# Reordering the head of a decoder layer: key-weight rests, self-attention and three key projections

## What was changed

Four things are reordered; no operation is added or taken away. On the load queue the second context block goes ahead of the third and fourth key-weight load, and the first rows of self-attention ahead of its second columns. VectorE makes the first four key rests before it touches self-attention's first scores, and the second round of self-attention moves behind all eight rests; the first `norm_keys` moves ahead of the first `add_messages`. ScalarE's calls follow that order. TensorE projects `keys(0, 0)`, `keys(1, 0)` and `keys(0, 1)` in a row and only then turns the first probabilities.

```diff
--- before.py
+++ after.py
@@ -364,11 +364,13 @@
 
             load_cols(0)
             load_ctx(0)
-            for n in range(4):
-                load_kv(n)
+            load_kv(0)
+            load_kv(1)
             load_ctx(1)
+            load_kv(2)
+            load_kv(3)
+            load_rows(0)
             load_cols(1)
-            load_rows(0)
             for n in range(4, 8):
                 load_kv(n)
             one = lambda a: a.rearrange("(a d) -> a d", a=1)
@@ -697,15 +699,15 @@
             split_kv(0, 4)
             self_exp(0)
             split_kv(4, 6)
-            save_probs(0)
             square_keys(0, 0, 0)
             split_kv(6, 8)
-            self_exp(1)
             square_keys(1, 1, 0)
             square_keys(2, 0, 1)
+            save_probs(0)
+            self_exp(1)
+            square_keys(3, 1, 1)
             save_probs(1)
             self_exp(2)
-            square_keys(3, 1, 1)
             save_keys(0, 0)
             save_keys(0, 1)
             for i in range(2, B):
@@ -924,23 +926,23 @@
                                          op0=ALU.mult, op1=ALU.add).then_inc(s.a_added, 1)
 
             dve.wait_ge(s.consts, 1)
+            split_kv(0, 4)
             self_scores(0)
-            split_kv(0, 4)
+            split_kv(4, 6)
             self_probs(0)
-            split_kv(4, 6)
-            self_scores(1)
             split_kv(6, 8)
-            self_probs(1)
             dve.wait_ge(s.const_dma, 16 * N_CONST_DMA)
             dve.scalar_tensor_tensor(out=wqk[:], in0=qn_c[:], scalar=HEAD_SCALE, in1=kn_c[:],
                                      op0=ALU.mult, op1=ALU.mult).then_inc(s.wqk_done, 1)
             dve.tensor_scalar(gate_hl[:, :, 0, :], gate_raw[:], 1.0, None, ALU.mult).then_inc(s.gate_hi_done, 1)
             dve.wait_ge(s.gate_hi_done, 1)
             rest(gate_hl[:, :, 1, :], gate_raw[:], gate_hl[:, :, 0, :]).then_inc(s.gate_lo_done, 1)
+            self_scores(1)
             key_means(0)
+            self_probs(1)
+            norm_keys(0)
             add_messages(0)
             self_scores(2)
-            norm_keys(0)
             self_probs(2)
             key_means(1)
             add_messages(1)
@@ -1284,14 +1286,14 @@
             pe.wait_ge(s.consts, 1)
             self_scores(0)
             keys(0, 0)
+            keys(1, 0)
+            keys(0, 1)
             turn_probs(0)
             self_scores(1)
-            keys(1, 0)
-            keys(0, 1)
+            keys(1, 1)
             messages(0)
             turn_probs(1)
             self_scores(2)
-            keys(1, 1)
             messages(1)
             turn_keys(0, 0)
             turn_keys(0, 1)
```

## The program it belongs to

```python
# self-attention: at each of the 512 columns l, the 8 batch entries attend to one another
q = transpose(x, (2, 0, 1));  prob = softmax(q @ q.T / sqrt(128))     # per column l
x = layernorm(x + (x + transpose(prob @ q)))
# cross-attention: 32 heads of 128, keys and values shared by groups of 4
q = rmsnorm(heads(x @ wq.T));  k = rmsnorm(heads(ctx @ wk.T));  v = heads(ctx @ wv.T)
x = layernorm(x + softmax(q @ k.T / sqrt(128) + mask) @ v @ wo.T)
# two of three experts for each batch entry, chosen by a gate on its first token
x = layernorm(x + sum(top_val * expert(x)))
```

## The kernel as it stood

| | before |
|---|---|
| time, median of 3 runs | 781.35 us (779.53 to 782.66) |
| the profiled execution: its time, its span | 783.43 us, 781.7 us |
| TensorE busy | 748.2 us (96%) |
| VectorE, ScalarE, GpSimd busy | 530.9, 419.1, 365.4 us |
| TensorE busy in 0 to 10 / 10 to 20 / 20 to 30 / 30 to 40 us | 3.29 / 9.96 / 8.23 / 10.00 us |

### Profiler output for the unedited kernel

The page is one execution under the profiler, slowest core; times in us unless marked ns, Lnnn a source line. Parts: engine busy times, 40 slices in busy tenths (PEclk is TensorE's granted clock), DMA queues, the critical chain, the costliest instruction groups (busy, mean ns, idle before and its releaser), DMA issues. The chain is left out here.

```text
span 781.7 us, 12266 instructions
## 1 busy us (share of the span) xinstructions
PE 748.2 (96%) x3774; PEld 625.3 (80%) x3774; DVE 530.9 (68%) x1098; ACT 419.1 (54%) x1564; POOL 365.4 (47%) x331
## 2 busy tenths in 40 slices
PE   6999999799999999999999999999999699999996
PEld 5788788588888888888888888888888577778885
DVE  6776520567677777777777777777778874693636
ACT  4456233665666666666666665766656543323221
POOL 5453523526456456357357356365353649900101
PEclk9999999899999999999999999999999999999999
DMA  9542001223332333333333333333223233300101
GB/s 292 184 162 68 28 15 33 89 87 98 113 108 95 108 102 101 122 99 106 107 111 107 98 105 110 108 97 111 78 83 108 81 109 95 109 0 1 55 0 55
DMA packets 69249, 72.99 MB, mean 93 GB/s; under 512 B 8256, under 2 KB 43200, under 8 KB 69184
## 3 DMA queue, kind: packets, MB, share of 16 engines
q1 hardware_dynamic: 69184, 72.20, 29.6%
HBM read 53.30 MB, written 18.87 MB: 92 GB/s over the span
## 5 line engine op out<-in xcount | busy, mean ns | idle before, releaser
L498 POOL TENSOR_TENSOR q_rstd<-q_ms,neghalf 128x4 f32<-128x4 f32 x64 | 64.6, 1009 | 207.2 <-DVE q_ms L1011 207.2
L766 ACT ACTIVATE sx<-sx,neg_max 128x128 f32<-128x128 f32 x256 | 99.8, 391 | 54.9 <-DVE neg_max L1025 54.9
L650 ACT ACTIVATE at_hi<-bank 128x512 fp32r<-128x512 f32 x64 | 38.4, 600 | 97.5 <-PE bank L1211 97.4
L1020 DVE SCALAR_TENSOR_TENSOR sx<-bank,q_rstd,mask_sb 128x128 f32<-128x128 f32 x256 | 72.0, 343 | 4.6
L1368 PEld LDWEIGHTS bank<-k_t,q_t 128*128 128x128 f32 x512 | 66.8, 191 | 8.4 <-ACT q_t L650 3.6
L1390 PE MATMUL bank<-wo_hi_a,at_hi 128*128 128x512 f32 x176 | 72.7, 413 | 0.0
L1368 PE MATMUL bank<-k_t,q_t 128*128 128x128 f32 x512 | 67.5, 275 | 3.1 <-ACT q_t L650 3.1
L498 POOL TENSOR_TENSOR rstd<-ve,neghalf 128x1 f32<-128x1 f32 (+1 forms) x18 | 11.8, 654 | 124.0 <-DVE ve L980 118.3
L1349 PE MATMUL bank<-wq_hi_a,x_hi 128*128 128x512 f32 x176 | 69.4, 394 | 0.0
L1351 PE MATMUL bank<-wq_hi_a,x_lo 128*128 128x512 f32 x176 | 69.3, 394 | 0.0
L1350 PE MATMUL bank<-wq_lo_a,x_hi 128*128 128x512 f32 x176 | 69.2, 393 | 0.0
(11 more groups left out here) (188 smaller groups left out, 2124.3 us busy)
## 6 DMA issues: line engine op xcount, KB each, us to landing
p_dram<-p_b SPq DMA_DIRECT2D x64, 256.0 KB, 2.0
pt<-p_dram SPq DMA_DIRECT2D x256, 64.0 KB, 2.0
raw<-wq_t SPq DMA_DIRECT2D x32, 256.0 KB, 2.8
raw<-wo_t SPq DMA_DIRECT2D x32, 256.0 KB, 2.8
raw<-w SPq DMA_DIRECT2D x24, 256.0 KB, 2.7
cols<-x_cols SPq DMA_DIRECT2D x8, 256.0 KB, 3.1
ctx_raw<-ctx_t SPq DMA_DIRECT2D x8, 256.0 KB, 4.3
wk_raw<-wkv_t SPq DMA_DIRECT2D x8, 256.0 KB, 4.8
```

Of the source, the lines that this page charges most:

```text
L498: return pool.tensor_tensor(dst, src, neghalf[:, 0:n], ALU.pow)
L650: return act.activation(dst, src, ACT.Copy)
L766: ins = act.activation(sx[:, h, :], sx[:, h, :], ACT.Exp, bias=neg_max[:, h:h + 1], accum_out=esum[:, h:h + 1])
L1020: ins = dve.scalar_tensor_tensor(out=sx[:, h, :], in0=pb[0][:, bass.ts(h, P)], scalar=q_rstd[:, t % 2, h:h + 1], in1=mask_sb[:], op0=ALU.m ...
```

## Measured

New time over old: 1.0026, so close to no change.

The changed kernel took 783.48 us (median of 22 runs, 781.39 to 786.07), the kernel before 781.35 us (median of 22 runs, 778.95 to 785.05): ratio 1.0026, 95% interval 1.0013 to 1.0038. It is slower by a quarter of a per cent. Timed once more it took 781.54 us (11 runs) beside 780.56 us (15 runs), ratio 1.0016 (1.0002 to 1.0031).

A forecast was written before the change was run, and what follows sets the result against it. TensorE, 96% busy, was taken to bound the kernel: 1.4 us plus 0.90 us gained in the head, less up to 1.3 us waiting for the second norm, leaves 1.0 to 2.3; 781.35 less 1.5 gives 779.9 us, range 778.0 to 782.0.

The forecast's parts named there:

- the forecast gain of 2.3 us in the head: Head, TensorE: the third context block would start 2.3 us earlier, from 1.4 us plus 0.90 us.
- The earlier start: First projection on TensorE: the first key rest begins near 5.9 us, so the projection starts about 1.7 us earlier.
- the wait for the second half's last rests: Second half of the first keys on TensorE: still waits about half a microsecond for its last rests.
- a gain of 1.4 us at that point: Second half of the first keys: the gain put there after the wait for its last rests, 1.4 us.
- The wait of 0.90 us for the normed keys: First turn of the keys on TensorE: normed keys found ready, moved ahead of the next self-attention round; 0.90 us gained.
- the next wait, for ScalarE's copy, stays: TensorE, behind the first turn of the keys: the wait for ScalarE's copy stays; no new size given.
- The way to slower that the prediction named: First rounds: delayed self-attention chain holds TensorE at probability turns, some 1 us beyond the gain, about 782.5 us; slower: 0.03.
- The forecast wait of up to 1.3 us for the second norm: Second context block: second norm again starts near 31 us, so the early TensorE waits for it up to 1.3 us.
- the head's difference is carried on: Behind the head: TensorE was saturated, so what is left, 1.0 to 2.3 us, is carried to the end.
- the time stays within 0.5% of before: Whole kernel: time within 0.5% of before, chance 0.92; faster by over 0.5% had 0.05, slower 0.03.
- it falls by 1.5 us: Whole kernel: 781.35 us less 1.5, predicted 779.9 us.

The follow-up runs named there:

- second pair: Changed kernel and kernel before, nothing edited, each executed and timed once more: 781.54 us beside 780.56 us, ratio 1.0016.
- four variants: Changed kernel with VectorE's first scores first (781.13 us), ScalarE's copies of two key weights first (781.89), loads as before (780.92), or six extra matmuls in TensorE's wait (781.73).
- first pair: First profiled executions of the changed kernel and the kernel before, nothing further edited; medians 783.48 us and 781.35 us.

## Looking back

### Why the prediction was wrong

The main cause: the forecast gain of 2.3 us in the head did not come, and about 1.0 us was lost instead. Moving the first four key rests ahead of self-attention on VectorE let TensorE start 1.15 us earlier (7.61 against 8.76; 1.58 in a second pair of executions), but the rests of the second key half did not come earlier with them: the seventh ended at 19.32 and 18.63 us, in before at 18.66 and 19.10. TensorE stood still for it for 1.54 us (2.23 in the second pair), and the lead was spent. Behind that the new order of the turns makes the second turn of the first keys about 1.0 us later, in both executions of the changed kernel and in all four variants of it (9.46 to 9.50 us for work that took before 8.47 and 8.48). Where the clock stayed up, TensorE left the head 1.06 us later than before; where the granted clock fell to 0.50 behind the wait, 3.72 us later. With VectorE's order of the first scores and rests alone put back, the wait was gone, but so was the early start: the second turn came at 30.61 us, 0.33 before the execution of the changed kernel with the clock up, and the kernel took 781.13 us beside 781.1 of before. In the head, then, the wait for the rests is why nothing was gained, and the later turns and the clock are why time was lost.

Point by point:

- The earlier start was forecast at 1.7 us and was 1.15 and 1.58 us. That step held in the main; it fell short because ScalarE's first copies, waiting for the key weights' DMA, began at 6.03 and 5.75 us instead of the 5.24 that the forecast took from before.
- The step that failed is the wait for the second half's last rests, forecast at "about half a microsecond", which left a gain of 1.4 us at that point (1.7 less a half is 1.2; the prediction does not say where the rest comes from). The wait was 1.54 and 2.23 us, and what was left was a loss of 2.73 us or nothing (0.04 us late). Two things went into it. ScalarE's copies of the fifth and sixth key weight began at 14.03 and 13.35 us instead of 12.9. And the forecast has no price for GpSimd's split of the third context block, which ran beside the later rests from about 15 to 18 us: a rest takes 0.68 us alone and took up to 1.77 us there. In the kernel before VectorE's late rests began at 17.98, when GpSimd had finished at 17.57.
- The wait of 0.90 us for the normed keys went, as forecast. But the prediction looked only at that one. Two others came in its place, 0.41 us for the second round's probabilities and 0.62 us for a sum that now stands behind the norm on VectorE, and "the next wait, for ScalarE's copy, stays" was wrong: it grew from 0.87 to about 1.44 us, because that copy stands behind the third exponential, whose scores VectorE now makes behind the norm. These three waits were nearly the same (0.41 to 0.44, 0.61 to 0.63, 1.44 to 1.45 us) in all kernels with this order, with or without the wait for the rests. Read from the order of the calls, and not shown by a run: the 0.41 us come from TensorE, which now has one key half instead of two between the second scores and their turn, the rest from the norm moved ahead on VectorE.
- The way to slower that the prediction named, self-attention's chain holding TensorE at the turns of the probabilities in each of the first rounds, for about 782.5 us, was seen in part: there was no wait at the first turn and 0.41 us at the second.
- The forecast wait of up to 1.3 us for the second norm did not come, since TensorE was late itself.
- That the head's difference is carried on held from 34 to 145 us: in the first pair the 3.72 us, in the second the 1.08 us stand unchanged to there. Near 150 us the granted clock fell in both executions of before and in neither of the changed kernel; most of the delay went there, and by 200 us nothing of it was left in either pair.
- The clock was not in the sum at all. In the execution where it fell behind the wait, TensorE needed 4.33 us from the end of the wait to the end of the same work (19.38 to 23.71), in the one where it stayed 2.75 us (18.69 to 21.44): the fall cost 1.6 us.
- That the time stays within 0.5% of before, with a chance of 0.92, was right (ratio 1.0026); the forecast that it falls by 1.5 us was not.

What stays open: how often the clock falls in the changed head (once in the two executions seen, and in none of four variants), and so how the 1.0 to 2.1 us of the medians divide between the later turns and the clock. The order of the turns alone was not put back in a run; that it costs 1.0 us is read from the traces. And the medians don't follow the head one to one: the kernel with VectorE's order of scores and rests put back was 0.7 to 1.2 us late at the second turn of keys, yet its median was not above before's. At an equal mean granted clock over the whole run it was slower (781.57 us in 2 runs against 780.44 in 5 at 0.993; 781.10 in 3 against 779.47 in 2 at 0.997), and the changed kernel was slower by about 2 to 3 us. That fits a delay of 1 us or more from the head which a higher clock later on partly hides in the medians, but no profiled execution shows it reaching the end.

### What to carry to other kernels

When one engine's work is moved ahead, follow the work that it displaces through every in-order queue, until it comes back to the engine that matters: here a faster first step brought nothing, since an exponential on ScalarE held up the copies for the later rests. Price a VectorE operation by rows in which GpSimd does what it will do beside it. And below about 2 us don't trust one profiled execution against another: align the two traces step by step, take the verdict from many runs, and compare runs of equal granted clock where each run's clock is on record.

### What the runs showed of the hardware

- A VectorE subtraction of two 128x512 tiles in SBUF that begins while GpSimd works on SBUF ends about 0.55 us after GpSimd's operation: at 18.63 after 18.09 in the second execution of the changed kernel, at 18.83 after 18.28 with ScalarE's copies moved ahead, at 17.82 after 17.27 with VectorE's first scores moved ahead. This looks like exclusion and not like sharing. The Trainium skill says so in "SBUF — State Buffer" (SBUF: two separate sides): VectorE with two SBUF inputs and GpSimd lock their common port pair for a whole instruction. These rows agree, and 0.55 us is close to the 0.68 us of a whole rest.
- The granted clock fell to 0.50 behind a wait of 1.54 us in one execution of a kernel, and not behind 2.23 us in another execution of the same kernel, nor behind 1.56 us with the loads' order put back. In the first the fall added 1.6 us to the wait, so a wait of TensorE can cost twice its length, and the same order of instructions does not always pay this.
